# VectorE's order around two mix levels, feed-forward set-up inside the drain with 32 unrolled steps, and input prepared one sequence at a time

### What is the reference?

```python
q, k = short_conv(h @ Wq, cq), short_conv(h @ Wk, ck)        # 4 taps, then silu
v, w = short_conv(h @ Wv, cv), l2norm(short_conv(h @ Ww, cv))
g, beta = log_sigmoid(h @ Wf1 @ Wf2), sigmoid(h @ Wb)
for t in range(T):                                           # per head
    Sk = Sk * exp(g_t) + k_t (x) (beta_t * w_t)
    Sv = Sv * exp(g_t) + (beta_t * w_t) (x) v_t
    o_t = softmax(q_t Sk * SCALE) Sv
o = rmsnorm(o) * norm_w * sigmoid(h @ Wg1 @ Wg2 + bg2)
x = layernorm(h + o @ Wo)
y = (silu(x @ w_gate * s_gate) * (x @ w_up * s_up)) @ w_down * s_down
out = layernorm(x + y)
```

### What does the change do?

Three parts are changed, and no arithmetic is dropped.

1. In a slot VectorE does mix level 0 before `descend` of score level r=1 instead of after it and after a convolution tap, and mix level 5 in round r=7, after `descend(7)`, instead of in round 6, before it.
2. The feed-forward weights are fetched when the last projection is done; casts, statistics, norms and transposes of the sequences are spread over the drain slots and the first feed-forward steps. The loop over four sequences becomes one unrolled run of 32 steps; the residual sum and second norm of a sequence are done between steps of the next one, the sum of the down product goes to one of two pairs of PSUM banks by turns, which VectorE clears first.
3. Input is loaded, transposed and split one sequence at a time. Only sequence 0 is prepared ahead of slot 0; its first products, and all of the other sequences, are put into slots 0 and 1, between their other work. The masks are made in 28 instead of 56 operations, some of them after the work of slot 0, and the head's weights are split in four parts instead of three. The placement of tensors in memory changes with that.

```diff
# VectorE, in each slot
                 if u1:
                     conv_tap(dve, u1, 0, 0)
                     conv_tap(dve, u1, 0, 1)
+                if u3:
+                    mixable(dve, u3, 0)
+                    mix(dve, 0)
                 if u2:
                     descend(dve, u2, 1)
...
+                    if u3 and r == 7:
+                        mixable(dve, u3, 5)
+                        mix(dve, 5)
-                    if u3 and r < 8:
+                    if u3 and 1 < r < 6:
                         mixable(dve, u3, r - 1)
-                    if u2 and r == 1 and u3:
-                        mix(dve, 0)
...
-                    if u3 and 1 < r < 8 or u3 and r == 1 and not u2:
+                    if u3 and 1 < r < 6:
                         mix(dve, r - 1)
+                    if u3 and r == 7:
+                        mixable(dve, u3, 6)
+                        mix(dve, 6)
# VectorE, at the end of a slot, and the feed-forward steps
+                if s.tail in (0, 1):
+                    attention_stats(dve, s.tail)
+                if s.tail == 2:
+                    attention_norm(dve, 1)
+                    attention_stats(dve, 2)
...
-            for b in range(B + 2):
-                if b < B:
-                    attention_stats(dve, b)
-                if 1 <= b <= B:
-                    attention_norm(dve, b - 1)
-                if b >= 2:
-                    lows(dve, b - 2)
-            with dve.Fori(0, B) as b:
-                for f in range(FT):
...
+            for i in range(STEPS):
+                b, f = i // FT, i % FT
...
+                if i == 0:
+                    attention_norm(dve, 2)
+                    attention_stats(dve, 3)
+                if i == 2:
+                    attention_norm(dve, 3)
+                if i in (1, 3, 5):
+                    lows(dve, (i + 1) // 2)
+                if i % FT == 6 and i < STEPS - FT:
+                    clear_down(dve, b + 1)
+                if b and f in (1, 2):
+                    residual(dve, b - 1, 2 * f - 2)
+                    residual(dve, b - 1, 2 * f - 1)
+                if b and f == 3:
+                    final_stats(dve, b - 1)
+                if b and f == 5:
+                    final_norm(dve, b - 1)
# SyncE
-            sp.wait_ge(acc_done, 4 * B * H)
+            sp.wait_ge(proj_ps_ready, 5 * B * H)
             for i, (w, tiles) in enumerate(((w_gate, KT), (w_up, KT), (w_down, FT))):
# TensorE
-            pe.wait_ge(x_in, 16)
-            pe.wait_ge(mask_ready, 3)
-            for g in range(NT * KT // 4):
...
+            pe.wait_ge(ident_ready, 2)
+            turn_x(pe, 0)
+            pe.wait_ge(xT_lo, KT)
...
+                if s.n == 0:
+                    first_products(pe, 0)
+                    beta_products(pe, 0)
+                    beta_flip(pe, 0)
+                if s.n == 1:
+                    turn_x(pe, 2)
...
+                    if s.n < 2 and r == 1:
+                        turn_x(pe, (1, 3)[s.n])
+                    if s.n < 2 and r == 3:
+                        first_products(pe, (1, 3)[s.n])
...
+                    if s.tail == 1 and r == 2:
+                        turn_y(pe, 0)
...
-            with pe.Fori(0, B) as b:
-                for f in range(FT):
+            for i in range(STEPS):
+                b, f = i // FT, i % FT
...
+                if i in (1, 3, 5):
+                    turn_y(pe, (i + 1) // 2)
+                if i >= 2:
+                    down(i - 2)
```

More of the change, by code:

```diff
@@ L105, in build @@
         setup_lo_sb = sb("setup_lo_sb", [P, SETUP], F32R)
-        stacks.pop().close()
         stacks.append(ExitStack())
+        hT_hi = sb("hT_hi", [P, KT, B * T], F32R)
+        hT_lo = sb("hT_lo", [P, KT, B * T], F32R)
+        w_raw = sb("w_raw", [P, 4, KT, P])
+        w_hi = sb("w_hi", [P, 4, KT, P], F32R)
+        w_lo = sb("w_lo", [P, 4, KT, P], F32R)
+        f1T = sb("f1T", [P, B * T])
+        conv = sb("conv", [P, 3, T])
+        th = sb("th", [P, 2, T])
+        fexp = sb("fexp", [P, T])
+        qk = sb("qk", [P, 2, T])
+        A = sb("A", [P, C, T])
+        A_lev = sb("A_lev", [P, IN_CHUNK, C, P // 2])
+        UT = sb("UT", [P, 2, T])
+        UT_top = sb("UT_top", [P, 5, P])
         U = sb("U", [P, 2, IN_CHUNK, T // 2])
         U_top = sb("U_top", [P, P])
-        hT_hi = sb("hT_hi", [P, KT, B * T], F32R)
-        hT_lo = sb("hT_lo", [P, KT, B * T], F32R)
-        f1T = sb("f1T", [P, B * T])
+        wT = sb("wT", [P, 2, T])
+        vN = sb("vN", [P, 2, T])
+        gT = sb("gT", [P, 2, T])
+        tot = sb("tot", [P, 4, T])
         g1T = sb("g1T", [P, B * T])
@@ L300, in grow_W, with cut_masks @@
             nc.gpsimd.tensor_tensor(w, w, block_tot(u3.par, lev, 0), ALU.mult).then_inc(W_step, 1)
+        def cut_masks(pool, lev):
+            L = 1 << lev
+            n = P // 2 // L
+            for e in range(2):
+                m = masks[:, lev].rearrange("p (q e) (n l) -> p q e n l", e=2, l=L)[:, :, e]
+                before = 1 + 4 * (IN_CHUNK - 1 - lev) + 2 * e
+                nc.gpsimd.affine_select(out=m, in_=m, compare_op=ALU.is_ge, fill=0.0, base=(L - P) * e,
+                                        pattern=[[0, 2], [2 * L if e else -2 * L, n], [0, L]], channel_multiplier=1)\
+                    .then_inc(mask_ready, 1)
+                pool.wait_ge(mask_ready, before + 1)
+                nc.gpsimd.affine_select(out=m, in_=m, compare_op=ALU.is_ge, fill=0.0, base=P - 1 if e else L - 1,
+                                        pattern=[[0, 2], [-2 * L if e else 2 * L, n], [0, L]], channel_multiplier=-1)\
+                    .then_inc(mask_ready, 1)
         def grow_W_ends(pool, u3):
@@ L438, in layer_norm, with final_norm, attention_rstd, final_rstd @@
                 .then_inc(ffn["var_eps2"], 1)
-            dve.wait_ge(ffn["rstd2"], b * 1 + 1)
+        def final_norm(dve, b):
+            dve.wait_ge(ffn["rstd2"], b + 1)
             for c in range(C):
-                nc.vector.tensor_scalar(tile(c), tile(c), mv[:, c, 0:1], rs[:, c:c + 1], ALU.subtract, ALU.mult)\
-                    .then_inc(ffn["done"], 1)
+                a = acc[:, b * C + c, :]
+                nc.vector.tensor_scalar(a, a, mv[:, c, 0:1], rs[:, c:c + 1], ALU.subtract, ALU.mult).then_inc(ffn["done"], 1)
+        def attention_rstd(pool, b):
+            pool.wait_ge(ffn["var_eps"], b + 1)
+            r = rs[:, b * C:(b + 1) * C]
+            nc.gpsimd.tensor_tensor(r, r, consts[:, 1, :], ALU.pow).then_inc(ffn["rstd"], 1)
+        def final_rstd(pool, b):
+            pool.wait_ge(ffn["var_eps2"], b + 1)
+            nc.gpsimd.tensor_tensor(rs[:, 0:C], rs[:, 0:C], consts[:, 1, :], ALU.pow).then_inc(ffn["rstd2"], 1)
+        def highs(act, b):
+            for k in range(KT):
+                act.wait_ge(ffn["yT_ps"], b * KT + k + 1)
+                nc.scalar.activation(yT_hi[:, k, b * T:(b + 1) * T], turn_bank(k), ACT.Copy).then_inc(ffn["yT_hi"], 1)
+        def turn_y(pe, b):
+            pe.wait_ge(ffn["norm"], b * C + C)
+            wait(pe, ffn["yT_lo"], b * KT)
+            for k in range(KT):
+                for c in range(C):
+                    last = nc.tensor.transpose(turn_bank(k)[:, c * P:(c + 1) * P], y[:, b * C + c, k * P:(k + 1) * P],
+                                               ident[:, :])
+                last.then_inc(ffn["yT_ps"], 1)
         GROWN_EARLY = 4
@@ L716, in outputs, with turn_x @@
             last.then_inc(o_ps_ready, 1)
+        X_IN = (x_in_0, x_in_1, x_in_2, x_in_3)
+        def turn_x(pe, b):
+            pe.wait_ge(X_IN[b], 16)
+            if b:
+                pe.wait_ge(first_sb, 2 * b)
+                pe.wait_ge(beta_step, 3 * b - 1)
+            for k in range(KT):
+                for c in range(C):
+                    last = nc.tensor.transpose(mix_ps[:, k, c * P:(c + 1) * P], acc[:, C * b + c, k * P:(k + 1) * P],
+                                               ident[:, :])
+                last.then_inc(xT_ps, 1)
@@ new lines, in high_x, with low_x @@
+        def high_x(act, b):
+            for k in range(KT):
+                act.wait_ge(xT_ps, KT * b + k + 1)
+                nc.scalar.activation(hT_hi[:, k, b * T:(b + 1) * T], mix_ps[:, k, :], ACT.Copy).then_inc(xT_hi, 1)
+        def low_x(dve, b):
+            for k in range(KT):
+                dve.wait_ge(xT_hi, KT * b + k + 1)
+                cols = slice(b * T, (b + 1) * T)
+                nc.vector.tensor_tensor(hT_lo[:, k, cols], mix_ps[:, k, :], hT_hi[:, k, cols].bitcast(F32), ALU.subtract)\
+                    .then_inc(xT_lo, 1)
@@ new lines, in first_products, with first_copies @@
+        def first_products(pe, b):
+            pe.wait_ge(setup_lo, 1)
+            pe.wait_ge(xT_lo, KT * (b + 1))
+            high, low = setup_weights(setup_hi_sb), setup_weights(setup_lo_sb)
+            cols = slice(b * T, (b + 1) * T)
+            for i in range(2):
```

(189 more changed lines are left out.)

306 lines of the change are left out of this document (125 added, 181 removed).

### What does the profiler show before the change?

The page is one execution under the profiler, slowest core; times in us unless marked ns, Lnnn a source line. Parts: engine busy times, 40 slices in busy tenths (PEclk is TensorE's granted clock), DMA queues, the critical chain, the costliest instruction groups (busy, mean ns, idle before and its releaser), DMA issues.

```text
span 2136.1 us, 41666 instructions
## 1 busy us (share of the span) xinstructions
PE 1961.0 (92%) x12064; PEld 1609.5 (75%) x12064; DVE 1750.6 (82%) x4091; ACT 1401.1 (66%) x3935; POOL 1430.1 (67%) x2461
## 2 busy tenths in 40 slices
PE   7799999999999999999999999999999999997676
PEld 6578777777778787777777787877777777775565
DVE  1788888888888888888888888888888888883555
ACT  2566777767767767777677777677776776773332
POOL 4367676777777776767777777767677777765233
PEclk8899999999999999999999999999999999998798
DMA  2000000000000000000000000000000000000000
GB/s 62 11 2 1 16 2 14 3 15 3 15 3 15 3 2 16 2 15 2 15 3 15 2 15 3 1 16 1 15 3 15 3 15 3 5 1 7 11 20 20
DMA packets 41737, 20.68 MB, mean 10 GB/s; under 512 B 13745, under 2 KB 41521, under 8 KB 41521
## 3 DMA queue, kind: packets, MB, share of 16 engines
q1 hardware_dynamic: 41520, 18.10, 3.1%
HBM read 15.99 MB, written 2.10 MB: 8 GB/s over the span
## 4 chain that ended last, share of the span: by engine, by line
PE 70%; DVE 12%; issue 8%; POOL 7%; ACT 2%; DMA 1%; DVEq 0%; SPq 0%; POOLq 0%; ACTq 0%
PE proj_ps L609 15%; PE mix_ps L693 11%; PE V_ps L664 8%; PE work_ps L721 7%; PE work_ps L727 6%; PE tr_ps L633 4%; DVE conv L479 4%; PE V_ps L642 3%; PE proj_ps L1281 3%; PE mix_ps L700 2%; PE work_ps L713 2%; DVE A L602 2%; PE proj_ps L1312 2%; POOL fused_lo L879 2%; DVE U L461 2%
## 5 line engine op out<-in xcount | busy, mean ns | idle before, releaser
L479 DVE SCALAR_TENSOR_TENSOR conv<-proj_ps,coefs,conv 128x511 f32<-128x511 f32 (+2 forms) x768 | 563.4, 734 | 11.3 <-ACT conv L334 4.3
L300 POOL TENSOR_TENSOR W<-W,tot 128x256 f32<-128x256 f32 x384 | 273.1, 711 | 200.1 <-PE mix_ps L693 200.1
L693 PE MATMUL mix_ps<-W,U 128*128 128x128 f32 x1792 | 299.9, 289 | 54.0 <-DVE A L602 41.4
L828 POOL TENSOR_TENSOR A_lev<-A,masks 128x256 f32<-128x256 f32 x448 | 322.9, 721 | 10.7 <-ACT A L377 10.7
L693 PEld LDWEIGHTS mix_ps<-W,U 128*128 128x128 f32 x1792 | 256.0, 191 | 91.4 <-DVE A L597 52.8
L664 PE MATMUL V_ps<-A_lev,UT 128*128 128x128 f32 x1792 | 284.2, 281 | 26.0 <-DVE V_ps L574 25.9
L602 DVE COPY_PREDICATED A<-masks,mix_ps 128x256 f32<-128x256 uint32 x448 | 268.2, 599 | 8.7 <-PE mix_ps L693 8.7
L664 PEld LDWEIGHTS V_ps<-A_lev,UT 128*128 128x128 f32 x1792 | 235.6, 191 | 51.5 <-DVE V_ps L574 51.3
L472 DVE TENSOR_TENSOR wT<-wT,tot 128x128 f32<-128x128 f32 x768 | 223.1, 331 | 41.9 <-DVE U L461 1.4
L574 DVE TENSOR_TENSOR V_ps<-V_ps,tot 128x256 f32<-128x256 f32 x384 | 164.9, 429 | 91.5 <-PE V_ps L664 91.2
L609 PE MATMUL proj_ps<-hT_hi,w_hi 128*128 128x512 f32 x512 | 223.1, 436 | 8.7 <-DVE conv L479 7.4
(11 more groups left out here) (175 smaller groups left out, 4738.5 us busy)
## 6 DMA issues: line engine op xcount, KB each, us to landing
acc<-in_L_attn_hidden_states SPq DMA_DIRECT2D x1, 2048.0 KB, 8.6
w_raw<-in_L_attn_Ww SPq DMA_DIRECT2D x16, 128.0 KB, 2.3
w_raw<-in_L_attn_Wq SPq DMA_DIRECT2D x16, 128.0 KB, 2.4
w_raw<-in_L_attn_Wk SPq DMA_DIRECT2D x16, 128.0 KB, 2.4
w_raw<-in_L_attn_Wv SPq DMA_DIRECT2D x16, 128.0 KB, 2.4
wo_raw<-in_L_attn_Wo SPq DMA_DIRECT2D x16, 128.0 KB, 2.2
out_x<-acc SPq DMA_DIRECT2D x4, 512.0 KB, 2.9
wf_head<-in_L_attn_Wf SPq DMA_DIRECT2D x16, 64.0 KB, 1.9
```

The lines of the kernel that those rows point to most:

```text
L300: nc.gpsimd.tensor_tensor(w, w, block_tot(u3.par, lev, 0), ALU.mult).then_inc(W_step, 1)
L479: nc.vector.scalar_tensor_tensor(y_, proj_ps[:, CONV_BANK[i], 0:T - back], filt(u, i, KW - 1 - back), y_, ALU.mult, ALU.add).then_inc(conv ...
L693: last = nc.tensor.matmul(mix_ps[:, half, p * P:(p + 1) * P], Ulev(u3, lev)[:, p * P:(p + 1) * P], after_odd(W[:, p * T // 2:(p + 1) * T / ...
L828: nc.gpsimd.tensor_tensor(dst, diag_after_odd(lev), mask_cols(lev), ALU.mult)\
```

### How long did it take before?

| | before |
|---|---|
| time, median of 3 (us) | 2137.21 (2136.2 to 2137.25) |
| profiled execution: its time / its span (us) | 2138.05 / 2136.1 |
| mean granted TensorE clock | 0.975 |
| PE busy | 1961.0 us (92%) |
| DVE busy | 1750.6 us (82%) |
| ACT busy | 1401.1 us (66%) |
| POOL busy | 1430.1 us (67%) |
| chain that ended last | PE 70%, DVE 12%, issue 8%, POOL 7%, ACT 2% |

### Faster or slower?

The edit saved 4.7% of the run time.

The changed kernel takes 2037.59 us (median; 2035.48 to 2040.10), the kernel before 2137.23 us: a ratio of 0.9533, 95% interval 0.9517 to 0.9548, so 4.7% faster. The prediction said 2031 us.

The account below looks back on a forecast made before the run. The prediction took TensorE, busy 92% of the span, to set the pace in the slots, with most of its lack there waits for VectorE. Savings of 43 + 15 + 28 + 20 = 106 us gave 2031 us, between 1990 and 2075.

Parts of the forecast that it names:

- The slots: Some 61 slots: mix reorder fills VectorE's idle time, cutting two TensorE waits, 0.7 of at most 1.06 us each: 43 us.
- The start: Before slot 0: three quarters of first and beta products (12.81 and 16.66 us) move into partly idle slots 0 and 1: 15 us.
- Feed-forward set-up: At the end: 38.1 us of bare set-up mostly moves under the drain and first steps, at some cost: 28 us.
- Between sequences: Feed-forward part: TensorE's three idle times of 5.29 us, with short waits and slow restarts, less hidden residual work: 20 us.
- The other side: Slots: mix level 0 before descend waits for TensorE's products, 3 us a slot, 183 us lost, 2257 us; slower had chance 0.03.

### Why was the prediction right?

It forecast 2031 us, 106 us less, as a sum of four terms; 2037.59 us were measured, 99.6 us less. The main cause is that VectorE's work was taken out of places where TensorE waited for it. In the slots the mix order is worth 37 to 39 us (37.2 us alone; 38.8 us when only it is put back). Between the feed-forward sequences TensorE's three idle times of 5.29 us went when VectorE's residual sum and norm were spread, and that stage fell by 22.5 us. Drain and feed-forward set-up gave 23.5 us and the start 11.6 us, by the stages of the traces. All four terms had about the right size, but not all for the reason that was given: the start was right by luck, and two others lean on a reading or a wait that did not hold.

- **The slots: 43 us forecast, 41.1 us measured.** The size was right, its source only half. The prediction counted on two TensorE waits, 0.69 us a slot for the mix copy and 0.37 us for `descend`, and took 0.7 of the 1.06 us. Moving mix level 0 alone gave 35.4 us and took the first wait away, less a new wait of 0.16 us for GpSimd's `W` in many slots. Moving mix level 5 alone also took its wait away, but gave only 3.5 us: 0.30 of 0.36 us came back at the outputs, which wait for a copy that was pushed back with it. The forecast did not say that the second wait would only move; that its deduction for VectorE's small slack covered this was luck.
- **The start: 15 us forecast, 11.6 us measured.** The forecast held that three quarters of the first and beta products would fill idle time of TensorE in slots 0 and 1. That step failed: between its first transposes and VectorE's first score maximum TensorE idled 15.7 us, against 16.0 us before the change. The first transposes began 4.4 us sooner, because only a quarter of the input has to land for them. And the same 332 matmuls up to there took 7.0 us less busy time. Of these, 6.0 us are the 96 beta products: in one line they took 16.66 us at a mean granted clock of 0.62; in four lots between other work they took 10.6 us at 0.89 to 1.00. The forecast priced neither, so its size came near by luck. This is read from the traces; no run changed the start alone.
- **Feed-forward set-up: 28 us forecast, 23.5 us measured.** The step that failed is the reading of the chain: 1963.75 us was taken for the end of the last output product, but that was the last but one. TensorE's timeline has the last one, before and after the change (start us, us, instruction, idle before):

```profile
1968.45 1.99 PE L1292 MATMUL work_ps<-wo,tg 128*128 128x256 f32 x8 [0.84 <-DVE tg L1109]
```

```profile
1921.13 1.99 PE L1480 MATMUL work_ps<-wo,tg 128*128 128x256 f32 x8 [0.84 <-DVE tg L1296]
```

  Before, it ended at 1968.45 + 1.99 = 1970.44 us, so 31.5 us lay bare, not 38.1. After the change 2.6 us do (1923.12 to 1925.70 us). Of the 28.9 us hidden, 5.4 us were given back: from the last score maximum to the last output product the drain takes 33.1 us instead of 27.8. The chain of waits in the changed kernel's drain shows how (start us, us, what):

```profile
1903.07 0.85 PE tr_ps L498 x4
1903.93 0.87 PE V_ps L498 x4
...
1904.82 0.60 ACT yT_hi L490
1905.41 1.17 ACT squares L1105 x8
...
1907.00 1.02 POOL rms L994
1908.02 0.65 POOL W L293
```

  ScalarE's copies of the transposed first norm stand ahead of its squares; the squares hold up GpSimd's `rms`, that holds up `W`, and TensorE's mix product waits for it, 4.02 us where the same product waited 1.26 us before:

```profile
1956.82 1.19 PE L693 MATMUL mix_ps<-W,U 128*128 128x128 f32 x4 [1.26 <-POOL W L300]
```

```profile
1908.80 1.19 PE L751 MATMUL mix_ps<-W,U 128*128 128x128 f32 x4 [4.02 <-POOL W L293]
```

  This is read from the traces; no run moved those copies.
- **Between sequences: 20 us forecast, 22.5 us measured.** The forecast counted three idle times of 5.29 us, short waits and slow restarts. The cause was as said: VectorE's residual sum and norm, 7.2 us each time. With the loops of the kernel before written out and nothing else, the time fell by 3.8 us and TensorE still idled 5.0 us at each change of sequence. With the residual and the norm put back in one piece into the changed kernel, the time rose by 30.2 us, more than the whole term, as TensorE then idled 9.3 us three times. The Trainium skill (Runtime: NRT & Kernel Launch, section Instruction fetch mechanics) says that a taken branch out of the prefetched pages stalls the fetch, and names this as a reason to unroll fully; here all turns of the loops together are worth 3.8 us, and whether the loop's body left those pages no run shows.
- **The other side**, a slot held up by the mix copy ahead of `descend`, did not come: the copy fits where VectorE had waited 0.75 us a slot, and after the change that wait has 0.2 us in all.

Still open is whether 2.7 us of the slots depend on the rest of the change (the order took 36.3 us off them alone and 39.0 us within it). These are one profiled execution each, and the four executions of the changed kernel differ by 4.6 us in all, so these traces do not settle it.

### What carries over to other kernels?

Price a move in an engine's fixed order by where the moved instruction lands: it pays when it fills idle time of its own engine, as mix level 0 did, and pays little (3.5 us for mix level 5) when a later wait, as at the outputs, hangs on a copy that it pushes back. When work between two passes bounds a gap, spread that work over the next pass. Here writing out the loop alone left a gap of 5.0 us of 5.3, and a pipeline that runs on across the passes, with its second pair of banks, made it 9.3 us as long as the work stood in one piece. Before a row's time is used as a price, look at the granted clock in that stretch: 16.66 us of beta products became 10.6 us when the clock was higher. In the chain of waits, check in the timeline that an instruction taken for the last one of a stage is the last.

### What did the runs show of the hardware?

TensorE's busy time hid a wait. With mix level 5 alone moved, the same 11110 matmuls between the marks show more busy time than before (1759.75 us):

```profile
98.42:1940.28 1841.86, 1772.63 (x11110) 1447.35 (x11108) 1611.75 (x3758) 1306.14 (x3748) 1327.67 (x2289) 1.00 0.03 7
```

The stretch is 2.6 us shorter with 12.9 us more busy time: idle time that no row names is counted as busy, since ends of matmuls are modelled. A wait that vanishes from the list is worth only what the distance between the marks says.

TensorE's clock moved with the gaps. In the kernel before, the eight gate and up products that followed its idle 5.29 us took 3.42 us, at a mean granted clock of 0.53; eight of a later step took 1.86 us at 1.00:

```profile
2038.26:2041.68 3.42, 3.42 (x8) 2.69 (x9) 1.88 (x3) 1.81 (x3) 1.30 (x2) 0.53 0.33 111
2042.63:2044.49 1.86, 1.86 (x10) 1.51 (x9) 0.03 (x2) 0.73 (x2) 0.31 (x1) 1.00 0.00 0
```

Three such restarts make, as an estimate from these two rows, 3 x 1.56 = 4.7 of the 22.5 us. The feed-forward part had a granted clock of 0.88 before and 0.93 without the gaps.

The clock also fell without a gap. In the line of 96 beta products TensorE did nothing else and had no idle time, and the granted clock fell to 0.50 (1.2 GHz); in lots of 24 between other work it stayed at 1.00 (2.4 GHz) in three of four. The start as it was before shows the long line again in the runs that changed only the mix level 5 (15.74 us) and only the loops (16.45 us). The mean clock of the whole stage, 0.86 before and after, does not show it.
